# Graph attention with residual and layer norm: the order of VectorE's row sums, and of one pair of dot products on ScalarE, in the first fifteen blocks

**Profiler page.** How to read it: one execution, slowest core, us unless ns; L and a number is a source line. 1 busy time by engine, 2 the same in 40 slices (tenths; PEclk the granted TensorE clock), 3 DMA queues, 4 the chain that set the end, 5 groups by cost and what they waited for, 6 DMA issues and landing times.

```text
span 216.6 us, 2702 instructions; the slowest of 8 cores (215.1 to 216.6 us)
## 1 busy us (share of the span) xinstructions
PE 206.0 (95%) x794; PEld 148.3 (68%) x794; DVE 185.5 (86%) x192; ACT 133.3 (62%) x309; POOL 162.0 (75%) x77
## 2 busy tenths in 40 slices
PE   8799999999999999999999999999999999999960
PEld 6434574665758676776887685858885888888840
DVE  0347899999979789998999999989999999994482
ACT  2236784789667547686764959477738775444361
POOL 0024899789999989797998998887979797970210
PEclk9999999999999999999999999999999999999997
DMA  5899999999999998855572999574735600000023
GB/s 104 266 352 319 346 336 329 346 339 339 309 326 318 325 343 298 272 163 203 157 251 85 265 289 289 188 207 140 240 125 189 198 2 0 0 8 2 2 79 124
DMA packets 14951, 45.87 MB, mean 212 GB/s; under 512 B 1360, under 2 KB 3920, under 8 KB 14928
## 3 DMA queue, kind: packets, MB, share of 16 engines
q1 hardware_dynamic: 14928, 45.62, 65.5%
HBM read 44.57 MB, written 1.05 MB: 211 GB/s over the span
## 4 chain that ended last, share of the span: by engine, by line
PE 73%; POOL 10%; DMA 4%; issue 4%; ACT 2%; DVE 2%; SPq 2%; ACTq 0%; DVEq 0%; POOLq 0%
PE acc L801 56%; PE acc L815 14%; POOL w_lo L345 6%; DMA x_sb<-x_quads 4%; POOL x_work L319 3%; POOL x_lo L326 1%; PE sum_ps L849 1%; ACT res L574 1%; PE row_ps L849 1%; PE sum_ps L865 1%; SPq L412 1%; SPq L409 1%; ACT x_work L487 0%; DVE res L694 0%; DVE bn L722 0%
## 5 line engine op out<-in xcount | busy, mean ns | idle before, releaser
L345 POOL TENSOR_TENSOR w_lo<-w,w_hi 128x1024 fp32r<-128x1024 f32 x49 | 116.7, 2407 | 17.3 <-DVE x_lo L326 12.6
L613 DVE SCALAR_TENSOR_TENSOR w<-row_ps,node_q,adj_sb 128x1024 f32<-128x1024 f32 x63 | 80.4, 1276 | 7.3 <-PE acc L815 4.9
L530 ACT CAST w_hi<-w 128x1024 fp32r<-128x1024 f32 x50 | 52.3, 1046 | 47.5 <-DVE w L613 44.9
L647 DVE SCALAR_TENSOR_TENSOR sum_ps<-w,node_v,sum_ps 128x1024 f32<-128x1024 f32 x63 | 80.4, 1276 | 0.3
L801 PE MATMUL acc<-w_hi,x_hi 128*128 128x512 f32 x200 | 58.6, 414 | 0.0
L801 PE MATMUL acc<-w_lo,x_hi 128*128 128x512 f32 x200 | 54.2, 392 | 0.5 <-POOL w_lo L345 0.3
L801 PE MATMUL acc<-w_hi,x_lo 128*128 128x512 f32 x200 | 53.6, 389 | 0.0
L815 PE MATMUL acc<-w,x_whole 128*128 128x512 f32 x112 | 50.1, 592 | 0.2 <-DVE w L623 0.2
L801 PEld LDWEIGHTS acc<-w_hi,x_hi 128*128 128x128 f32 x200 | 37.5, 188 | 12.8 <-issue 5.8
L319 POOL TENSOR_TENSOR x_work<-x_sb,dst_vec 128x1024 f32<-128x1024 f32 (+1 forms) x15 | 35.0, 2333 | 13.9 <-DMA x_sb<-x_quads 13.9
L801 PEld LDWEIGHTS acc<-w_lo,x_hi 128*128 128x128 f32 x200 | 37.2, 188 | 9.9 <-POOL w_lo L345 2.4
(11 more groups left out here) (57 smaller groups left out, 77.9 us busy)
## 6 DMA issues: line engine op xcount, KB each, us to landing
adj_sb<-adj SPq DMA_DIRECT2D x63, 512.0 KB, 9.6
x_sb<-x_quads SPq DMA_DIRECT2D x6, 1024.0 KB, 15.8
x_sb<-x_quads SPq DMA_DIRECT2D x3, 512.0 KB, 14.2
rows_t<-x_rows_t SPq DMA_DIRECT2D x2, 512.0 KB, 8.6
res<-x_rows SPq DMA_DIRECT2D x1, 1024.0 KB, 10.0
out<-res SPq DMA_DIRECT2D x4, 256.0 KB, 3.1
x_sb<-x_quads SPq DMA_DIRECT2D x2, 256.0 KB, 7.5
adj_sb<-adj SPq DMA_DIRECT2D x2, 256.0 KB, 9.9
```

Of the source, the lines that this page charges most:

```text
L345: ops.tensor_tensor(w_lo[:, b % RING, :], w[:, b % RING, :], w_hi[:, b % RING, :].bitcast(F32), ALU.subtract).then_inc(made, 1)
L530: nc.scalar.copy(w_hi[:, b % RING, :], w[:, b % RING, :]).then_inc(hi_ready, 1)
L613: nc.vector.scalar_tensor_tensor(w[:, b % RING, :], row_ps[:, :], node_q[:, b:b + 1], adj_block(b).bitcast(U32), ALU.max, ALU.min).then_in ...
L647: made = nc.vector.scalar_tensor_tensor(sum_ps[:, :], w[:, b % RING, :], v, sum_ps[:, :], ALU.mult, ALU.add)
```

**Timings so far.**

- profiled execution: 218.54 us, span 216.6 us on the slowest core (215.1 to 216.6)
- PE busy: 206.0 us (95%)
- DVE busy: 185.5 us (86%)
- POOL busy: 162.0 us (75%)
- ACT busy: 133.3 us (62%)
- weights `w`, L613, DVE: 63 of 1276 ns
- sums, L647, DVE: 63 of 1276 ns
- `w_hi`, L530, ACT: 50 of 1046 ns
- `w_lo`, L345, POOL: 49 of 2407 ns
- chain that ended last: PE 73%, POOL 10%, DMA 4%

**Task.**

```python
h = x @ W.T
src, dst = h @ a1, h @ a2
e = leaky_relu(src[:, None] + dst[None, :], negative_slope=0.2)
e = where(adj == 0, -9e15, e)
attention = softmax(e, axis=1)          # 8192 x 8192
x = layernorm(x + attention @ h, axis=-1)
```

**Patch.** Before, the sums lag three blocks behind the weights up to block 6, and blocks 7 and 8 each make two, so that from block 9 the lag is one. Now each of blocks 3 to 12 makes one sum with a lag of three; blocks 13 and 14 make two each; from block 15 the lag is one as before. On ScalarE the first piece of the dots of batch 5 moves from behind `w_hi` of block 9 to behind `w_hi` and `x_hi` of block 10. No instruction is added or removed.

```diff
-SUMS_AT = {0: (), 1: (), 2: (), 3: (0,), 4: (1,), 5: (2,), 6: (3,), 7: (4, 5), 8: (6, 7), BLOCKS - 1: (BLOCKS - 2, BLOCKS - 1),
-           **{b: (b - 1,) for b in range(9, BLOCKS - 1)}}
+SUMS_AT = {0: (), 1: (), 2: (), **{b: (b - 3,) for b in range(3, 13)}, 13: (10, 11), 14: (12, 13),
+           **{b: (b - 1,) for b in range(15, BLOCKS - 1)}, BLOCKS - 1: (BLOCKS - 2, BLOCKS - 1)}
...
-           7: [(4, range(2))], 8: [(4, range(2, 4))], 9: [(5, range(2))], 11: [(5, range(2, 4))],
+           7: [(4, range(2))], 8: [(4, range(2, 4))], 10: [(5, range(2))], 11: [(5, range(2, 4))],
```

**Predicted.** TensorE was taken to bound the kernel, losing 0.95 us in blocks 9 and 10 and about 0.3 in block 12; with about 1.1 to 1.25 us kept, 219.4 - 1.2 = 218.2 us, range 217.7 to 219.2.

**Outcome.** New time over old: 0.9964, so close to no change.

The changed kernel takes 218.68 us where the kernel before takes 219.4 us in the same job; the ratio is 0.9964 with a 95% interval of 0.9949 to 0.998. In a second job, timed again, the ratio was 0.9947 (0.9925 to 0.9969). It is faster both times, by about 0.8 and 1.2 us. (Some executions, of either kernel, ran with one or two pairs of cores at a much lower clock and took 240 us or so, and single ones took over 1.5% more than the fastest of their kernel; the comparisons and medians leave both kinds out.)

What follows compares the result with a forecast made beforehand.

Steps and rivals of the forecast that it cites:

- TensorE loses about 1.25 us to `w_lo` in blocks 9, 10 and 12: TensorE, blocks 9, 10 and 12: 0.95 us lost in 9 and 10, about 0.3 in 12, through VectorE's extra sums.
- 1.1 to 1.25 us reach the end: From block 13 to the end: VectorE has room to follow at weights 19 and 23, so about 1.1 to 1.25 us are kept.
- the time of the slowest core follows: Whole kernel: the gain kept to the end takes the time from 219.4 to 218.2 us.
- weights 9 to 13 come 2.6 us sooner: VectorE, blocks 9 to 13: with both extra sums taken out, these weights come 2.6 us sooner; weights 8 come 1.3 us sooner.
- ahead, as forecast: GpSimd, `w_lo` of blocks 9 to 12: 9 starts when 8 ends, about 40.7 us; some 2 us ahead by block 12.
- the double sums do no harm behind blocks 13 and 14: VectorE, blocks 13 and 14: two catch-up sums; weights 15 no sooner than before, but TensorE needs them only near 60 us.
- the `adj` tiles land just in time: Block 9's weights on VectorE: tile 9 lands at 37.0 us for weights that would start near 37.1.
- The way to the other side that was named: Early weights wait for adj tiles, catch-up makes weights 15 to 18 too late; ends at 219.9 us; slower given 0.07.
- the moved dots let `w_hi` of block 10, ScalarE's cast of the weights, pass: ScalarE, block 10: the moved dots let w_hi and x_hi pass; no size given.

**Why the prediction was right, and where it missed.**

The forecast was 218.2 us for 219.4, a gain of 1.2 us; measured were 218.68 us, a gain of 0.8 us by the ratio of 0.9964, and 1.2 us (0.9947) when it was timed again. The direction and the mechanism held; that the second ratio meets the 1.2 us so closely is in part luck, as the loss was read from one core and is smaller on others.

The main cause. VectorE makes the attention weights `w` of each block of 128 source nodes, GpSimd makes `w_lo` from them, and TensorE needs `w_lo` for its third pass over the block. Before the change, VectorE made two row sums after the weights of block 7 and two after those of block 8, which put off the weights of block 9, then GpSimd's `w_lo` of blocks 9, 10 and 12, and TensorE waited for each. This is shown by the time on TensorE from its first pass over block 5 to its first pass over block 13, "blocks 5 to 13" below. It was 24.42 to 25.27 us on the eight cores before and 23.92 to 23.95 us after; with the sums in the new order and the dots left where they had been, it was 23.92 to 23.95 us; and from block 13 to block 62 all these kernels took 139.2 us.

**That TensorE loses about 1.25 us to `w_lo` in blocks 9, 10 and 12, and that the sums are the reason: right for the core that was read.** Blocks 9 and 10 went from 6.39 to 5.44 us and the waits for `w_lo` disappeared from these blocks. How the loss was priced is worth keeping: not by the idle time of PE, which has one wait of 0.33 us there, in block 10 of the kernel before:

```profile
47.98 1.20 PE L801 MATMUL acc<-w_lo,x_hi 128*128 128x512 f32 x4 [0.33 <-POOL w_lo L345]
```

It was priced by the distance between the starts of the blocks against an undisturbed block of 2.72 us. The Trainium skill, Perfetto Trace Analysis, Tensor Engine Instruction, says that the profiler works out a matmul's end instead of observing it; the trace agrees, as PE counts as busy through most of the 0.95 us that blocks 9 and 10 lost.

**That 1.1 to 1.25 us reach the end: mis-sized.** The step took the loss of one core for that of all. It is 0.49 to 1.34 us by the core, 1.05 us on average over 16 traced cores of the kernel before, and the mean span of a core fell by 0.98 us. What a core loses depends on how far VectorE is ahead of TensorE when the late weights come: over 24 traced cores with the old order, the time from the start of the weights of block 9 to TensorE's first pass over block 9 and the loss add up to about 4.2 us, and from 4.3 us on 0.03 us at most is lost. VectorE had waited for `adj` tiles ahead of this (0.93 and 0.90 us before its weights 3 and 4 on the core that was read). TensorE's time of arrival goes by its own start, as long as it does not wait in blocks 2 to 4. With TensorE's filler matmuls taken out ahead of `row_ps`, it came to block 5 at 30.3 to 32.2 us (29.3 to 30.3 in the first trace of the kernel before), and then the old order of the sums cost nothing on five cores of eight; the change was worth only 0.2 us in a core's mean span, and the changed kernel without its filler had the mean span of the kernel before with it, 215.58 us: its lead of 0.98 us was gone. So where TensorE waits later on, the wait swallows a late start; where that wait is gone, the late start is passed on.

**That the time of the slowest core follows: not in full in the first job.** The trace gives two reasons; how much of the missing 0.4 us each explains is not shown, as only one execution was traced. The first is a late start. In the changed kernel's profiled execution TensorE's clock was at its lower level during part of the matmuls that make `row_ps`, on five cores, and they took 5.37 instead of 3.67 us; these cores came to block 2 at 21.92 to 22.46 us. Two of them, with blocks 5 to 13 at 23.93 us or less, still reached block 13 at 55.55 and 55.72 us, where the kernel before had its slowest at 55.54 us. By the distances above, the kernel before would have lost less in blocks 5 to 13 after such a start; this was not measured with its filler in place. The second is the end. The slowest core of that execution started its last matmuls 0.3 us sooner than the slowest core before (207.90 and 208.22 us) and still had the longer span, 217.1 against 216.6 us: between the last instruction on VectorE and the end, while the results are stored, it lost 0.8 us. The prediction had no term for either. The fall of the clock lies 20 us ahead of the first instruction that differs. Whether it comes more often in the changed kernel is open: the traces show it on 7 of 16 cores of the changed kernel, on 2 of 8 with the sums alone, and on none of 24 with the old order of the sums and the filler in place. But each trace is one execution, and the mean clocks of the others do not tell a fall at `row_ps` from one at the end.

**That weights 9 to 13 come 2.6 us sooner: too much.** On the slowest core of each kernel, weights 9 started at 37.59 instead of 39.73 us, 2.1 us sooner, and weights 13 at 48.05 instead of 49.26 us, 1.2 us sooner. Counted on each of the two from the start of its weights 7, that is 5.2 us instead of 7.6, and 15.7 instead of 17.1: 2.3 and 1.4 us sooner. With the sums three blocks behind the weights (a lag of three) the distance from weights to weights is 2.61 us, with a lag of one 2.38 us (40.20 to 42.81 us, and 42.11 to 44.50 us). The difference lies behind the sum: the next weights start 1.41 us after it instead of 1.19. In the ring of four slots the weights of block b need the sum of block b-4, and at a lag of three that is the very instruction in front of them. That this wait is the reason was argued from the program and not tried by itself. It cost nothing: GpSimd needed only 2.4 us for each `w_lo` and was ahead, as forecast: it ended that of block 12 at 51.91 us, 2.4 us before TensorE's pass with it at 54.27 us.

**That the double sums do no harm behind blocks 13 and 14: right, and with less room than forecast.** Weights 15 started at 55.60 us, 1.6 us later than before, where the forecast had them no sooner than before; TensorE came to block 15 at 60.62 us.

**That the `adj` tiles land just in time: right.** On the slowest core weights 9 started without waiting for their tile; the forecast start of 37.1 us became 37.59 us. The way to the other side that was named, early weights that wait for tiles on some core, did happen, but small: of the 32 cores traced with the new order of the sums, four waited for the tile of block 9 and one for that of block 13, 0.29 to 0.73 us, and TensorE lost 0.07 us at most.

**That the moved dots let `w_hi` of block 10, ScalarE's cast of the weights, pass: right.** It was more than a side matter, and still not needed. With the dots moved and the sums left as they were, 0.8 of the 1.3 us are gained (blocks 5 to 13 at 24.4 us, ratio 0.9977); beside the new order of the sums the moved dots bring nothing that shows on TensorE. They only take away a wait of 0.22 us of GpSimd for `w_hi`.

**What to carry to other kernels.**

Where a tuned kernel has one bottleneck engine, price a wait by the distance between the starts of its steps, against an undisturbed step, and do it on every core. A loss that depends on how two engines stand to each other differs from core to core, and the metric takes the slowest. A batch of deferred work (here, sums) belongs where the engine behind it has slack, and two cures of the same lateness do not add up. Once such a wait is gone, a late start that it used to swallow shows in the time, so look next at what makes the start late.

**What the runs showed of the hardware.**

TensorE was granted its lower clock in the middle of the matmuls of `row_ps`, on a core where they began at 10.09 us behind an idle time of 1.92 us, and not on one with an idle time of 1.49 us. With the filler matmuls in place, `row_ps` took 3.59 to 4.07 us on every traced core with an idle time of up to 1.75 us, and 5.10 to 6.34 us on each of the nine with 1.92 us or more. The idle time by itself does not tell it: without the filler, cores idle for 0.39 to 0.83 us took 4.64 to 5.65 us, and one idle for 3.54 us took 6.10 us. The Trainium skill, TensorE: Matmul & The Clock Gate, Part 1: The HAM clock gate, names the two levels, 1.2 and 2.4 GHz; the trace agrees, as the granted clock of single microseconds around `row_ps` was 0.50 or 1.00 but for those in which it changed.

VectorE started an instruction 1.19 us after the start of the one in front, of 1.28 us, where it did not have to wait for it, and 1.41 us after where the program has it wait for it: 0.22 us for a wait on its own last instruction. Of two sums in a row, where the second waits for the first, the two together took 2.67 us, so that the second started 1.39 us after the first. No run changed the wait by itself.
